# Gathering expert outputs without waits between the tiles

**Profile.** The page is one execution under the profiler, slowest core; times in us unless marked ns, Lnnn a source line. Parts: engine busy times, 40 slices in busy tenths (PEclk is TensorE's granted clock), DMA queues, the critical chain, the costliest instruction groups (busy, mean ns, idle before and its releaser), DMA issues.

```text
span 530.7 us, 11353 instructions
## 1 busy us (share of the span) xinstructions
PE 486.8 (92%) x4601; PEld 258.7 (49%) x4602; DVE 307.1 (58%) x814; ACT 371.4 (70%) x459; POOL 146.4 (28%) x133
## 2 busy tenths in 40 slices
PE   2974899999999999999998999998899999999996
PEld 1653123343454555454454332332366767776775
DVE  6799997734343434433521107148756993895895
ACT  3734888886889789889789889979734635543641
POOL 4049300120331131132000254525470647300120
PEclk9996699999999999999999999999999999999999
DMA  5200000093378788878723611100100010000000
GB/s 147 80 1 1 2 1 1 22 316 97 118 229 303 225 248 288 243 240 280 210 95 107 194 31 31 31 17 11 36 16 0 17 50 16 21 1 2 21 0 21
DMA packets 38541, 50.01 MB, mean 94 GB/s; under 512 B 3581, under 2 KB 20249, under 8 KB 38489
## 3 DMA queue, kind: packets, MB, share of 16 engines
q1 hardware_dynamic: 35524, 43.84, 25.6%
q0 software_dynamic: 2560, 5.25, 5.1%
q10 hardware_dynamic: 404, 0.20, 0.1%
HBM read 45.07 MB, written 4.19 MB: 93 GB/s over the span
## 4 chain that ended last, share of the span: by engine, by line
PE 48%; ACT 17%; DVE 6%; issue 5%; DMA 1%; POOL 0%; POOLq 0%; DVEq 0%
ACT region_b L545 11%; PE bank L1307 10%; PE bank L1560 9%; PE scores L1551 9%; PE scores L1293 5%; PE bank L1353 3%; PE bank L1341 3%; ACT xn L551 2%; PE bank L1363 2%; PE bank L1423 2%; DVE region_a L1052 2%; ACT L545 2%; ACT L551 2%; DVE base L1063 1%; PE bank L1318 1%
## 5 line engine op out<-in xcount | busy, mean ns | idle before, releaser
L545 ACT ACTIVATE region_b<-scores 128x1024 f32<-128x1024 f32 x256 | 242.6, 1044 | 52.2 <-PE scores L1293 51.9
L1307 PE MATMUL bank<-region_b 128*16 128x256 f32 x2048 | 147.6, 387 | 0.0
L1293 PE MATMUL scores<-region_b 32*128 32x512 f16 x512 | 84.8, 393 | 14.5 <-ACT region_b L545 13.5
L388 POOL DMA_INDIRECT region_a<-xn_rows,slot_token x32 | 32.6, 1017 | 161.8 <-DVE h_rows L893 108.4
L607 ACT ACTIVATE region_b<-scores,small_cols 128x512 f32<-128x512 f32 x64 | 43.6, 686 | 47.2 <-PE scores L1551 47.2
L1560 PEld LDWEIGHTS bank<-region_a,region_b 128*128 128x128 f32 x512 | 62.0, 192 | 15.1 <-issue 15.0
L1307 PEld LDWEIGHTS bank<-region_b 128*16 128x16 f32 x2048 | 41.4, 95 | 56.9 <-issue 41.0
L1293 PEld LDWEIGHTS scores<-region_b 32*128 32x128 f16 x512 | 21.0, 91 | 94.8 <-ACT region_b L545 68.7
L1560 PE MATMUL bank<-region_a,region_b 128*128 128x128 f32 x512 | 62.5, 275 | 0.0
L1551 PE MATMUL scores<-x_rows,region_a 128*128 128x512 f32 x128 | 60.8, 597 | 0.0
L1063 DVE SCALAR_TENSOR_TENSOR base<-bank,g,base 128x128 f32<-128x128 f32 x128 | 36.0, 344 | 26.4 <-PE bank L1560 26.0
(11 more groups left out here) (233 smaller groups left out, 556.6 us busy)
## 6 DMA issues: line engine op xcount, KB each, us to landing
region_a<-in_L_ffn_w SPq DMA_DIRECT2D x64, 512.0 KB, 5.1
region_a<-in_L_ffn_b SPq DMA_DIRECT2D x17, 128.0 KB, 7.2
slot_out<-slots_io SPq DMA_DIRECT2D x8, 256.0 KB, 8.4
region_a<-in_L_attn_x SPq DMA_DIRECT2D x4, 256.0 KB, 4.8
xn_rows<-xn SPq DMA_DIRECT2D x1, 1024.0 KB, 5.1
region_a<-in_L_ffn_W SPq DMA_DIRECT2D x1, 1024.0 KB, 6.2
out<-base SPq DMA_DIRECT2D x4, 256.0 KB, 2.3
region_a<-xn_rows,slot_token POOLq DMA_INDIRECT x32, 3.8
```

The costliest lines, as they stand in the source:

```text
L388: g.indirect_dma_start(ring_in[m % RING], None, xn_rows, bass.IndirectOffsetOnAxis(IDX[:, m:m + 1], 0), bounds_check=T - 1, oob_is_err=Tru ...
L545: a.activation(PR[:, n % PBUF, 2 * h:2 * h + 2, :], S[:, 2 * h:2 * h + 2, :], ACT.Exp, scale=SCALE).then_inc(s["exp_done"], 1)
L1293: last = mm(S[:, j], KT[head, hg, keys], QT[head, hg, BLK * c:BLK * c + BLK], start=True, stop=True)
L1307: last = mm(AV[32 * j:32 * j + VW, cols], VA[:, tile, HG * (g % NHG) + j, :], PR[:, st % PBUF, j, cols], start=(st == 0 and half == 0), st ...
```

**Timings so far.**

| | before |
|---|---|
| median of three runs | 534.26 us |
| profiled execution, its own time | 532.46 us |
| span in the trace | 530.7 us |
| TensorE matmul busy | 486.8 us (92%) |
| ScalarE busy | 371.4 us (70%) |
| VectorE busy | 307.1 us (58%) |
| GpSimd busy | 146.4 us (28%) |

**Reference program.**

```python
xn = _layernorm(x)
x = x + _L0_attn_ref(xn, ...) + _L0_ffn_ref(xn, ...)   # attention, 16 heads; 64 experts, top 3
xn = _layernorm(x)
x = x + _L1_attn_ref(xn, ...) + _L1_ffn_ref(xn, ...)   # RWKV time mix; 8 experts, top 2

# the end of _L0_ffn_ref
y = einsum('ech,ehd->ecd', h, w2) + b2[:, None, :]
rows = y[fe, minimum(pos, C - 1)] * (fg * valid)[:, None]   # three rows for each token
out = zeros_like(xf).at[tok].add(rows)
```

**Modification.** In each gather, the waits ahead of the second, third and fourth tile are left out: they held the next three DMAs until all earlier ones of the chunk had landed. The wait for the whole of chunk 0 ahead of the gather of chunk 1 is left out too. The waits of those who read the rows remain (`gathered[c]` at 16 x 12), as does the order of the queue.

```diff
             def gather(c):
                 for t in range(CH * c, CH * c + CH):
-                    if t > CH * c:
-                        pool.wait_ge(gathered[c], 16 * TOPK * (t - CH * c))
                     for k in range(TOPK):
                         g.indirect_dma_start(YGS[c % 2][:, t - CH * c, k, :], None, slot_out, bass.IndirectOffsetOnAxis(SLG[:, k, t:t + 1], 0),
                                               bounds_check=SLOTS - 1, oob_is_err=True).then_inc(gathered[c], 16)
...
             gather(0)
-            pool.wait_ge(gathered[0], 16 * TOPK * CH)
             gather(1)
             mix(0)
```

**Outcome.** New time over old: 1.0112, so slower.

The changed kernel is slower by about 1%: 539.05 us median of 10 runs (537.72 to 543.81) against 533.65 us of 10 runs of the kernel before (530.91 to 536.23). The ratio is 1.0112 with a 95% interval of 1.0078 to 1.0146, which is 4.2 to 7.8 us.

The account below looks back on a forecast made before the run. The prediction took the span to be set by a chain of TensorE, ScalarE and VectorE work with 0% of GpSimd. The change summed to 0 on that path, at most 0.5 us, giving 534.0 us, range 532.3 to 536.0.

Parts of the forecast that it names:

- some 31 us of GpSimd's idling: In the four gathers, nine waits inside and one between the first two go, removing up to about 31 us of idling.
- the combines of chunks 2 and 3 come about 7 us earlier, and nobody waited for them: GpSimd's own combines after the gathers of chunks 2 and 3 start about 7 us earlier, with no engine waiting on them.
- a sum of 0: Total effect on the path: 0, at most 0.5 us, the one time VectorE stood waiting.
- the way to a slower kernel: Chunk 3's combine, at about 435.5 us, could hold VectorE's multiply up to 2.75 us, giving 537.0 us; slower by over 0.5%: 0.09.

**Why the prediction was wrong.**

**The main cause.** Without three waits in the gather of chunk 2, GpSimd's combine of chunk 2 (its weighing and adding of the fetched rows, four instructions) starts at 384.59 us instead of 391.04 us, and runs beside VectorE's chain of twelve small operations for an inverse square root. Four of these last about as long as the GpSimd instruction beside them: 2.67, 1.12, 1.12 and 1.11 us instead of 0.16 to 0.17 us, which puts VectorE back by 5.3 us. TensorE waits 5.3 us for the copy of an attention tile that VectorE makes next, then works at half clock (0.50 granted), which costs 2.2 us more in the trace. With those three waits put back and all others out the kernel took 532.86 us (ratio 1.0005); with those three alone out 538.89 us (1.0122); with all gathers free and only the arithmetic of chunk 2 held until that copy was done 534.17 us (0.9996).

**Right: the waits themselves were worth nothing.** It was said that some 31 us of GpSimd's idling would go and that none of it lay on the path. The waits were miscounted as ten, with two of the 13 landings read from the trace staying: the change takes out twelve waits between tiles and one between two gathers, and all 13, 19.1 + 15.5 = 34.6 us, went. With 4.1 us of new gaps between the DMAs the idling fell by 30.5 us, so that the 31 us came close by luck; the argument doesn't hang on it. GpSimd only stood longer for VectorE's scan (21.13 us instead of 2.40 us), and leaving out the ten waits outside chunk 2 gave 532.86 us, no change within the interval of its ratio, 0.9965 to 1.0045. With all 13 out and the combine held, 534.17 us, there was no gain either.

**Wrong: "the combines of chunks 2 and 3 come about 7 us earlier, and nobody waited for them", so a sum of 0.** For chunk 2 the 7 us was right (6.45 us); the combine of chunk 3 came at 444.00 us instead of 442.92 us, as everything was 7.2 us late by then. Nobody waited for the results. But a list of who waits for a result doesn't show whom the work hinders while it runs. What was left out was a look at VectorE's timeline where the combine would land: in the kernel before, 384 to 391 us held the small operations, from 385.09 to 387.5 us, ahead of the copy that TensorE took up with no slack (copy done at 389.96 us, TensorE's next operation at 390.01 us).

**Half right: the way to a slower kernel.** It was named, GpSimd's combine against VectorE's work, but placed at chunk 3, priced at one instruction of 2.75 us, and given a small chance. At chunk 3 nothing happened, and only just: with only the waits of chunk 2 put back, the combine of chunk 3 began at 435.15 us, 0.12 us after VectorE's multiply had ended, and VectorE's next operations, with one operand in PSUM, kept their lengths (1.12 us for four, 0.69 us for one). Whether that multiply would have been held stays untested. At chunk 2 all four GpSimd instructions caught a small operation each, and the clock came on top, so the price was 5.3 + 2.2 us in the trace. That chunk 3 cost nothing was luck, by 0.12 us; the meeting at chunk 2 was not, as the same four operations were long in the profiles of all three kernels whose combine came early there.

**The profile before had shown the hindrance.** Two operations of VectorE of the same shape stand there one behind the other, the second beside GpSimd's instructions, whose rows follow:

```profile
359.29 0.74 DVE L1028 SCALAR_TENSOR_TENSOR region_a<-region_a,small_cols,h_rows 128x512 f32<-128x512 f32 x1
360.07 1.86 DVE L1030 SCALAR_TENSOR_TENSOR region_a<-region_a,small_cols 128x512 f32<-128x512 f32 x1
...
360.11 1.27 POOL L419 TENSOR_TENSOR region_a<-h_rows,region_a 128x512 f32<-128x512 f32 x1 [9.12 <-DVE region_a L1028]
361.33 1.72 POOL L422 TENSOR_TENSOR region_a<-region_a 128x512 f32<-128x512 f32 x1
```

0.74 us alone, 1.86 us beside GpSimd. Had the prediction used this pair, the hindrance would have been a term with a price.

The Trainium skill, page "SBUF — State Buffer", section "Who interferes with whom", says that VectorE and GpSimd share a port pair, that VectorE needs it for two inputs in SBUF or in a two-port mode, which `tensor_scalar` can enter, and that the later of the two blocks until the earlier has finished. The traces agree as far as they go: the four operations held up (1.11 to 2.67 us) were `tensor_scalar` or had two inputs, with all operands in SBUF, and each began after the GpSimd instruction beside it (384.70 us after 384.59 us); those with one operand in PSUM were not held up. Which port an operation takes no trace shows, and in the pair above VectorE's record begins 0.04 us before GpSimd's, so there the order is open.

**What to carry to other kernels.**

Before a wait is taken off an engine that has time to spare, look up what that engine does next, at what time it will then do it, and what the other engines are doing at that time. Where GpSimd's arithmetic may fall on a chain of small VectorE operations, each of its instructions can cost the chain nearly its own length (here about 2.5 us for one of 2.75 us and 0.95 us for each of 1.27 us). An explicit wait on the end of that chain keeps the order that the old waits gave as a side effect, as the held combine did at 534.17 us. It took back the loss and brought no gain.

**What the runs showed of the hardware that was not expected.**

- An operation of VectorE of 0.17 us can last as long as the GpSimd instruction beside it: 2.67 us next to one of 2.75 us. Between two GpSimd instructions one small operation of 0.16 or 0.17 us got through, and the next one was held again.
- Twenty-four indirect DMAs in a row went out about every 1.3 us, each issue taking 1.01 to 1.14 us; over all 48 the median from issue to landing was 2.8 us, against 2.9 us with the waits, so their number in flight cost nothing that can be seen.
- TensorE's clock fell to 0.50 after a pause of 5.3 us, and four products took 3.41 us in the chain instead of 1.72 us. It fell without such a pause as well. In the kernel that filled the pause with transposes, four such products at 447.07 us took 3.50 us, after a wait of 1.04 us and some 2 us of other matmuls; in the changed kernel the same work after the same wait took 1.98 us. With only the waits of chunk 2 taken out the granted clock was 0.60 and 0.54 from 384 to 388 us, while TensorE was busy all the time, and 48 matmuls took 4.47 us instead of 2.78 us. What decided it in these places stays open.
